# Layer 0's edges of a two-layer graph network: one sorted list, or two lists, the second sorted beside the first one's edges

**Profile.** How to read it: one execution, slowest core, us unless ns; L and a number is a source line. 1 busy time by engine, 2 the same in 40 slices (tenths; PEclk the granted TensorE clock), 3 DMA queues, 4 the chain that set the end, 5 groups by cost and what they waited for, 6 DMA issues and landing times. The chain is left out here.

```text
span 5005.5 us, 70270 instructions
## 1 busy us (share of the span) xinstructions
PE 3443.0 (69%) x14438; PEld 2105.0 (42%) x14438; DVE 2739.6 (55%) x6173; ACT 1091.1 (22%) x2533; POOL 3258.2 (65%) x3466
## 2 busy tenths in 40 slices
PE   2511388888888888888858766666666666666644
PEld 1511144444444444444447644444444444444433
DVE  8899766666666666666634333333333333333337
ACT  1300011111111111111125422222222222222223
POOL 0000377777777777777757477777777777777765
PEclk9755699999999999999989888888888888888865
DMA  3100277777777777777744355555555555555534
GB/s 88 37 0 0 96 262 262 262 262 262 263 263 263 263 263 263 263 263 262 263 146 143 120 154 163 157 156 158 157 155 157 159 158 159 153 158 161 157 112 120
DMA packets 393031, 896.55 MB, mean 179 GB/s; under 512 B 88092, under 2 KB 127428, under 8 KB 392868
## 3 DMA queue, kind: packets, MB, share of 16 engines
q1 hardware_dynamic: 221300, 554.54, 30.0%
q0 software_dynamic: 112896, 237.98, 18.4%
q10 hardware_dynamic: 58800, 103.64, 6.2%
HBM read 356.27 MB, written 539.54 MB: 179 GB/s over the span
## 5 line engine op out<-in xcount | busy, mean ns | idle before, releaser
L648 POOL DMA_INDIRECT e_rows<-h_dram,e_staged x1564 | 1481.5, 947 | 1041.8 <-DVE e_staged L641 642.2
L648 POOL DMA_INDIRECT e_rows<-message_dram,e_staged x1564 | 1476.3, 944 | 524.3 <-issue 443.8
L744 DVE SCALAR_TENSOR_TENSOR e_best<-e_best,mask,e_z 128x512 f32<-128x512 f32 x1564 | 1168.8, 747 | 646.6 <-PE e_z L702 466.6
L702 PE MATMUL e_z<-fc_w,e_hT 128*128 128x512 f32 x3128 | 1408.6, 593 | 0.0
L914 PE MATMUL e_z<-e_rows,ident_wide 128*128 128x512 f32 x782 | 525.1, 759 | 520.5 <-DMA e_rows<-message_dram,e_staged 520.0
L702 PEld LDWEIGHTS e_z<-fc_w,e_hT 128*128 128x128 f32 x3128 | 564.4, 190 | 562.6 <-issue 463.9
L641 DVE COPY e_staged<-index 128x4 int32 (+1 forms) x784 | 164.1, 210 | 985.2 <-PE e_z L917 979.8
L974 DVE SCALAR_TENSOR_TENSOR e_total<-e_total,mask,e_message 128x128 f32<-128x128 f32 x1564 | 542.4, 347 | 270.7 <-ACT e_message L944 98.3
L724 ACT COPY e_hT<-e_turned 128x512 f32<-128x512 f32 x391 | 228.8, 585 | 1994.2 <-PE e_turned L694 1810.5
L917 PEld LDWEIGHTS e_z<-wm_attr,e_attrT 128*128 128x128 f32 x3128 | 497.0, 226 | 246.8 <-issue 246.8
L917 PE MATMUL e_z<-wm_attr,e_attrT 128*128 128x128 f32 x3128 | 489.7, 308 | 0.0
(11 more groups left out here) (181 smaller groups left out, 2297.2 us busy)
## 6 DMA issues: line engine op xcount, KB each, us to landing
best_dram<-e_best SPq DMA_DIRECT2D x782, 512.0 KB, 3.4
result_dram<-e_total ACTq DMA_DIRECT2D x391, 256.0 KB
e_attr<-in_edge_attr_dram SPq DMA_DIRECT2D x391, 224.0 KB
e_rows<-h_dram,e_staged POOLq DMA_INDIRECT x1564
e_rows<-message_dram,e_staged POOLq DMA_INDIRECT x1564
e_attr<-in_edge_attr_dram SPq DMA_DIRECT2D x391, 30.0 KB
h_dram<-h SPq DMA_DIRECT2D x14, 448.0 KB, 3.0
message_dram<-between_message SPq DMA_DIRECT2D x14, 448.0 KB
```

Of the source, the lines that this page charges most:

```text
L648: pool.indirect_dma_start(rows[:, ch, j, :], None, table, bass.IndirectOffsetOnAxis(staged[:, ch, j:j + 1], 0)).then_inc(landed[ch], 16)
L702: mm = pe.matmul(z[j][:], hT[:, k, j, :], mem.fc_w[:], start=True, stop=True).then_inc(z_ready[j], 1)
L744: dve.scalar_tensor_tensor(best[:, ch, :, j, :], state, mem.mask[0][:, bass.ds(column(r, ch, j, 1), 1)], z[j][:].rearrange("p (i h) -> p i ...
```

**Old kernel.**

| | before |
|---|---|
| median of 3 runs | 5012.72 us (5012.39 to 5012.86) |
| profiled execution, own time | 5007.29 us |
| its span | 5005.5 us |
| PE, DVE, ACT, POOL busy | 69%, 55%, 22%, 65% |
| up to 581 us (sort, tables): DVE, PE busy | 516.86, 150.94 us |
| 581 to 2536 us (edges of layer 0): PE, DVE, POOL busy | 1709.19, 1303.19, 1470.31 us |
| 2536 to 2805 us (join, nodes between the layers): PE, DVE, POOL busy | 185.34, 95.81, 186.34 us |
| behind 2805 us (mostly layer 1): PE, DVE, POOL busy | 1397.54, 823.69, 1588.84 us |

**Computes.**

```python
h = maximum(layernorm(x), 0)
# layer 0
agg = segment_max(relu(h[dst] @ fc_w + fc_b), src)      # 512 wide
agg = maximum(agg, 0)
x = x + concat([h, agg], 1) @ weights_matrix
h = maximum(layernorm(x), 0)
# layer 1
msg = relu(concat([h[src], edge_attr], 1) @ W_msg + b_msg)
mean = segment_sum(msg, dst) / maximum(counts, 1)
u = concat([h, mean], 1) @ W_upd + b_upd
out = x + relu(layernorm(u) * gamma + beta + h)
```

**Modification.** Layer 0's edges become two lists, of 784 and 780 columns, each sorted by itself in 128 rows of 1024 keys. The first is sorted ahead of the edges. The second is sorted beside the groups of the first: VectorE's sort is cut into portions (a compare step, or the emptying of a transposed bank), one ahead of each group's scans, and two in every third of the first 47 groups. The run tables of all three lists (the third is layer 1's) are made in such portions too. The searches, now 196 of two spans, all lie in groups 182 to 387. The statistics of the first layer norm move from VectorE to ScalarE. The edge stage of layer 0 and the stage between the layers have no loops any more, gathers take their indices from the table itself, and each group is stored by one transfer. Runs of both lists are joined in one phase. Between the layers each node gathers one full row of each list, and VectorE takes the larger.

```diff
-ROW = 2048
+ROW = 1024
...
+        first, second = 784, 780
+        self.lists = (EdgeList(0, 0, P * first, first, 2), EdgeList(1, P * first, edges - P * first, second, 2),
+                      EdgeList(BY_DST, 0, edges, first + second, 4))
+        self.columns = first + second
...
+    def compare(stride, mirrored=False, last=False):
+        nonlocal n, step
+        low, high = halves(keys[step % 2], stride, mirrored)
+        low_to, high_to = halves(keys[(step + 1) % 2], stride, mirrored)
+        step += 1
+        reach(dve, of.compared, n)
+        if last:
+            g = low.shape[1] // 2
+            for part in (slice(0, g), slice(g, 2 * g)):
+                dve.tensor_tensor(low_to[:, part], low[:, part], high[:, part], ALU.min).then_inc(of.merged, 1)
+                dve.tensor_tensor(high_to[:, part], low[:, part], high[:, part], ALU.max).then_inc(of.merged, 1)
+            return
+        dve.tensor_tensor(low_to, low, high, ALU.min).then_inc(of.compared, 1)
+        dve.tensor_tensor(high_to, low, high, ALU.max).then_inc(of.compared, 1)
+        n += 2
...
+    def empty(q, m, signed):
+        dve.wait_ge(of.turned, QUARTERS * turns + q + 1)
+        to = keys[(step + 1) % 2][:, q * GROUP:(q + 1) * GROUP]
+        bank = of.banks[q % len(of.banks)]
+        if signed:
+            dve.tensor_tensor(to.rearrange("p (b r) -> p b r", r=P), bank[:].rearrange("p (b r) -> p b r", r=P),
+                              of.mem.flip[:, m:m + 1, :].to_broadcast([P, 4, P]), ALU.mult).then_inc(of.emptied, 1)
+        else:
+            dve.tensor_copy(to, bank[:]).then_inc(of.emptied, 1)
...
+    for level in range(1, ROW_LEVELS + 1):
+        compare(1 << (level - 1), mirrored=True)
+        yield
+        for j in range(level - 2, -1, -1):
+            compare(1 << j, last=(level == ROW_LEVELS and j == 0))
+            yield
+    for m in range(1, MERGES + 1):
+        for strides, signed in ((m, True), (ROW_LEVELS, False)):
+            empty(0, m, signed)
+            yield
+            empty(1, m, signed)
+            turns += 1
+            step += 1
+            dve.wait_ge(of.emptied, QUARTERS * turns)
+            for j in range(strides - 1, -1, -1):
+                compare(1 << j, last=j == 0)
+                yield
...
+def turn_keys(of, pe):
+    steps, turns = ROW_LEVELS * (ROW_LEVELS + 1) // 2, 0
+    def turn(q):
+        pe.wait_ge(of.merged, 4 * turns + 2 * q + 2)
+        if len(of.banks) == 1:
+            reach(pe, of.emptied, QUARTERS * turns + q)
+        bank = of.banks[q % len(of.banks)]
+        for b in range(4):
+            c = (q * 4 + b) * P
+            t = pe.transpose(bank[:, b * P:(b + 1) * P], of.keys[steps % 2][:, c:c + P], of.mem.ident)
+        t.then_inc(of.turned, 1)
+    for _ in range(steps - 1):
+        yield False
+    for m in range(1, MERGES + 1):
+        for strides in (m, ROW_LEVELS):
+            turn(0)
+            yield False
+            turn(1)
+            steps += 1 + strides
+            turns += 1
+            yield True
+            for _ in range(strides - 1):
+                yield False
+    yield False
+LAST_MERGED = 4 * 2 * MERGES + 4
+SORT_PORTIONS = ROW_LEVELS * (ROW_LEVELS + 1) // 2 + 2 * MERGES + MERGES * (MERGES + 1) // 2 + MERGES * ROW_LEVELS
...
+def fill_run_tables(of, dve):
+    mem, edges, seg = of.mem, of.edges, of.by_segment
+    n, T, keep = edges.n, edges.columns, edges.n == BY_DST
+    length, goes_on, whole, joined, run_value = (of.scratch.small[:, k:k + 1] for k in range(5))
+    same = of.scratch.difference[:, 0:T]
+    steps = of.steps
+    dve.tensor_scalar(same, seg[:], seg[:, 0:1], None, ALU.is_equal).then_inc(steps, 1)
+    dve.wait_ge(steps, 1)
+    dve.reduce_sum(length, same, axis=mybir.AxisListType.X).then_inc(steps, 1)
...
+            def measure(b):
+                at = slice(b * BATCH, (b + 1) * BATCH)
+                if b in first_in_part:
+                    part = first_in_part[b]
+                    act.wait_ge(x_landed[part], 32 if part == 2 else 16)
+                for t in range(BATCH):
+                    x_tile, column = tile_of(b, t)
+                    act.activation(junk[:, 0, t, :], x_tile, ACT.Identity, accum_out=total[:, column]
+                                   ).then_inc(totalled, 1)
...
+            units_after, turns, b = (1, 1, 2, 2, 2, 2, 1), 0, 4
+            assert b + sum(units_after) == batches + 1
+            for turned_all in turn_keys(of, pe):
+                if turned_all:
+                    turns += 1
+                    if turns % 2 == 0:
+                        for _ in range(units_after[turns // 2 - 1]):
+                            nodes(b)
+                            b += 1
...
+            for portion, _ in enumerate(sort_keys(of, dve)):
+                if portion % 10 == 4 and 1 <= portion // 10 <= batches:
+                    scale_and_shift(portion // 10 - 1)
...
+SORT_ROUNDS = 47
+def between_groups(s, g):
+    return 2 if g < SORT_ROUNDS and g % 3 == 2 else 1
...
+def searches(s):
+    first, second = s.lists[0], s.lists[1]
+    tiles = [(first, t) for t in range(s.tiles)] + [(second, t) for t in range(s.tiles)]
+    at, k = {}, 0
+    start, left = 182, len(tiles) - k
+    groups = s.groups - 2 - start
+    for i in range(left):
+        at[start + i * groups // left] = (*tiles[k], k)
+        k += 1
+    assert len(at) == len(tiles)
+    return at
...
+            for g in range(s.groups):
+                ch, (edges, c) = g % CH, column_of(g)
+                if g == first.groups:
+                    pool.wait_ge(index_made, 1)
+                reach(pool, h_turned[ch], g // CH)
                 for j in range(J):
+                    pool.indirect_dma_start(rows[:, ch, j, :], None, mem.h_dram,
+                                            bass.IndirectOffsetOnAxis(mem.index[edges.n][:, c + j:c + j + 1], 0)
+                                            ).then_inc(landed[ch], 16)
...
+        def beside_on_vector(dve):
+            yield from fill_run_tables(tables[0], dve)
+            yield from make_keys(sort, dve)
+            yield from sort_keys(sort, dve)
+            yield
+            yield
+            yield from unpack(sort, dve, unpacked, index_made, segments_made, mask_made)
+            yield
+            yield from fill_run_tables(tables[1], dve)
+            dst_given, keep = mem.segments[BY_DST], mem.mask[BY_DST]
+            dve.tensor_copy(dst_given[:], dst_given[:].bitcast(I32)).then_inc(dst_made, 1)
+            yield
+            dve.wait_ge(dst_made, 1)
+            dve.tensor_tensor(keep[:, 1:], dst_given[:, 1:], dst_given[:, 0:s.columns - 1], ALU.is_equal)
+            dve.memset(keep[:, 0:1], 0.0)
+            yield
+            yield from fill_run_tables(tables[2], dve)
...
+            work = beside_on_vector(dve)
+            for g in range(s.groups):
+                for _ in range(between_groups(s, g)):
+                    next(work, None)
+                if g in searched:
+                    edges, t, k = searched[g]
+                    compare_heads(search, dve, edges, t, k)
+                scan(g)
+                if g == first.groups - 1:
+                    dve.wait_ge(scanned, first.columns)
+                    dve.tensor_copy(mem.final[0][:], best[:, g % CH, J - 1, :]).then_inc(kept, 1)
+            assert next(work, "done") == "done"
...
+            def expand(g):
+                k = g % 2
+                pe.wait_ge(hT_ready[k], g // 2 + 1)
+                for j in range(J):
+                    reach(pe, scanned, (g - 1) * J + (j + 1))
+                    pe.matmul(z[j][:], hT[:, k, j, :], mem.fc_w[:], start=True, stop=True).then_inc(z_ready[j], 1)
+                    if j == 1:
+                        for _ in range(between_groups(s, g)):
+                            next(work, None)
+            for g in range(s.groups):
+                turn(g)
+                if g:
+                    expand(g - 1)
+                if g - 1 in searched:
+                    edges, t, k = searched[g - 1]
+                    select_span(search, pe, edges, k)
+            expand(s.groups - 1)
...
+                sp.dma_start(run_rows(mem.best_dram[edges.n][0:edges.rows, :], edges.columns)[:, c * H:(c + J) * H],
+                             best[:, ch].rearrange("p j h -> p (j h)")).then_inc(stored[ch], 16)
+                if g == sorted_beside:
+                    store_keys(sort, sp)
+                if g == sorted_beside + 1:
+                    load_sorted(sort, sp)
...
+            for n in numbers:
+                pool.indirect_dma_start(ends[n][:], None, tables[n],
+                                        bass.IndirectOffsetOnAxis(mem.first_end[n][:], 0)).then_inc(fetched[n], 16)
...
+            for tile in range(s.tiles):
+                t = tile % BATCH
+                reach(pool, best_turned, tile - BATCH + 1)
+                for n in range(2):
```

(335 more changed lines are left out.)

993 lines of the change are left out of this document (379 added, 614 removed).

**Effect.** Run time went down by 5.4%.

| | before | after |
|---|---|---|
| median | 5012.79 us | 4740.41 us (4740.01 to 4741.49) |
| ratio, 95% interval | | 0.9455 (0.9439 to 0.9472) |
| span of the profiled execution | 5005.5 us | 4739.6 us |

The change makes the kernel 272 us faster, 5.45%.

A forecast was written before the change was run, and what follows sets the result against it. GpSimd's gathers were taken to bound the edges. From 5012.7 us, 272 for an earlier first gather came off, 95 for gathers held by the added work was added, and 10 for the node stage came off: about 4825 us, range 4765 to 4895.

The forecast's parts named there:

- The edges are bound by GpSimd, and VectorE's free time nearly hides the second sort: Layer 0's edges: GpSimd takes 5.0 us per group of four gathers, leaving VectorE some 1.6 us free for 1.2 us portions.
- Each portion of the sort (one of its steps, run ahead of a group's scans) holds the gathers by 0.45 us: Edges: some 180 portions of second sort and tables delay GpSimd's gathers by an estimated 0.45 us each, 85 us.
- double portions cost 10 us more: Edges: groups that run two portions were charged 10 us on top of the 85 us.
- this term of the sum, 95 us: Edges: the total charge for work added beside the gathers, 85 us for portions and 10 us for groups with two.
- a gather of 2.13 us: Kernel before: a gather under VectorE work with both inputs from SBUF was read as 2.13 us instead of 0.944.
- The double portions and the denser searches fit: Edges: searches doubled in the second half stay under GpSimd's 5.0 us a group; groups with two portions cost 10 us.
- The first gather leaves at 295 us: Before the edges: the halved sort and removed statistics and tables bring the first gather from 567.64 to 295 us, gaining 272.
- The step of 1.3 us: First sort: a compare step on 512 columns takes about 1.3 us against 2.4; 153 steps take 199 us instead of 410.
- The stage between the layers gives back 10 us: Node stage behind the edges: 196 gathers of twice the bytes, starts per tile and 98 added merges, 10 us less in sum.
- The strongest way to a slower kernel, 5030 us: Edges lengthen by 300 us if portions hold gathers for their whole 1.25 us and TensorE or VectorE waits; slower: chance 0.04.
- The third term: Node stage behind layer 0's edges: 10 us less in sum.

**Why the prediction had the way right and the time 85 us too long.**

The main cause of the gain is that a whole sort of 128 rows of 1024 keys left the time in which nothing else of the edges could run and went into time that VectorE had free beside GpSimd. With that one sort put back ahead of the edges, and all the rest of the change kept, the kernel took 4950.42 us: hiding it is worth 210 us of the 272, and all the rest together some 61 us, 5011.77 less 4950.42. The traces put this rest down to the statistics of the layer norm, which ScalarE now does (28 us), and to a shorter start of the sort and a shorter way from it to the first gather (27 and 14 us); no run takes these apart. Splitting the list saves nothing by itself: the first sort takes 243 us and the second, put ahead of the groups, kept GpSimd waiting for 247, together 490, while the one sort before took 507 us with the 28 us of statistics in it, 479 without. That takes 11 of these 28, 27 and 14 us back.

- *The edges are bound by GpSimd, and VectorE's free time nearly hides the second sort.* Right. Beside the sort GpSimd's only idle time was the 0.30 us of issue behind each gather. With the sort left out the kernel took 4701.41 us, so 243 us of work cost 39 us where it was put.

- *Each portion of the sort (one of its steps, run ahead of a group's scans) holds the gathers by 0.45 us, 85 us in all, and double portions cost 10 us more.* That the sort holds gathers was right, the size was not: this term of the sum, 95 us, measured 42 us between the first gather and the last. That is about 0.23 us for each of some 180 portions (180 at 0.45 us are 81 us, not 85). From the sort's first compare to its last, 136 gathers were lengthened. Each of them started inside a compare, an operation with two inputs from SBUF, and ended 0.82 us behind the end of one: a start at 632.42 inside a compare from 632.32 to 633.00 cost 0.46 us, the mean was 0.30 us, the sum 41 us. The compares here last 0.69 us, and the emptying of a bank, which reads PSUM, held no gather. So the price goes with what is left of one operation, not with the time that VectorE works.

The estimate rested on a gather of 2.13 us in the kernel before, read as one under operations with two inputs from SBUF. That reading was wrong in part. An operation of that kind, of 1.37 us, ended at 568.16; the gather ended at 569.77, 0.13 us behind the end of a TENSOR_SCALAR with one input, the first line here. The next gather met operations with one input only, and it too was long:

```profile
568.67 0.97 DVE L295 TENSOR_SCALAR e_low<-e_difference 128x1564 int32<-128x1564 int32 x1
569.68 0.97 DVE L297 TENSOR_SCALAR e_difference<-e_difference 128x1564 int32<-128x1564 int32 x1
570.07 1.59 POOL L648 DMA_INDIRECT e_rows<-h_dram,e_staged  x1 [0.30 <-issue]
570.57 0.97 DVE L299 CAST span_steps<-e_low 128x1564 bf16<-128x1564 int32 x1
```

So some operations with one input seem to lengthen gathers as well. No run here singles them out, and the compares of the sort are not of that kind.

- *The double portions and the denser searches fit.* Right for the searches: between 1260 and 2200 us, where they run, gathers took 944 ns and GpSimd never waited longer than the 0.3 us of issue. The double portions had no cost of their own that can be seen: with the second input taken from PSUM, all portions kept their place and the kernel took 4702.99 us, as with no sort (4701.41).

- *The first gather leaves at 295 us.* Too late by 32 us; it left at 263.34 us, and this is the other term that was mis-sized, 304 us gained instead of 272. The step of 1.3 us was right (243 us for 153 steps and 14 turns, the transposes of all keys). After 199 us of steps and 46 us of turns, the prediction kept 50 us for the start, the store and load of the keys and waits on TensorE's node work. The start took 9.5 us and the way from the last compare to the first gather 10.7 us against 24.6 before. VectorE stood behind TensorE's node work twice, for 3.24 and 5.68 us, and both lie within the 243 us. So 20 us were needed instead of 50.

- *The stage between the layers gives back 10 us.* Not there: between the last gather of the edges and the last of that stage the sum is +1.6 us. From there to the end it is -5.3 us, about as much as two executions of the kernel before differ (5007 and 5013 us); but all four traces of the new kernel and its variants have 2182 to 2184 us there, against 2189 in the one trace before, and the cause is not shown. GpSimd's gathers bound that stage before and after. They no longer stop for the copy of their indices (0.70 us at each of 13 batch changes, 9 us), and they grew from 961 to 1016 ns (196 times 55 ns, 11 us). Most of that, 9.6 us, lies in gathers that start inside one of the 98 maxima of two gathered rows, which again read both inputs from SBUF. The prediction named the maxima, but gave their hold on the gathers no price.

- *The strongest way to a slower kernel, 5030 us*: it needed every portion to hold the gathers for its whole 1.25 us, and waits between TensorE and VectorE that reach GpSimd. Neither was seen: no gather was held by the sort beyond the end of one operation, by 0.53 us at most, and beside the sort GpSimd waited only for its own issue.

The two misses, 53 us and 32 us, both point the same way and make up the 85 us. The third term, 10 us forecast and 3.7 measured, points the other way, by about as much as the traced execution of the kernel before is shorter than its median (5007.29 against 5012.79 us).

The Trainium skill, SBUF — State Buffer, section Who interferes with whom, says that a VectorE instruction with two SBUF inputs contends with a GpSimd instruction that reads SBUF, and that one with at most one such input, outside the two-port modes, does not. The runs agree for the compares: 1009 ns a gather with both inputs in SBUF, 944 ns with one in PSUM.

**What to carry to other kernels.**

Where one engine sets the pace with long instructions of its own, as GpSimd does here at 1.25 us a gather, serial work of another engine can be cut into portions of about the time that this engine has free beside them; here 243 us cost 39 when placed that way. Price such work by its hold on the engine that sets the pace (which operands its operations read, and how long a single one lasts), not by its busy time: with one operand in PSUM as many operations of the same length cost nothing that can be seen. And take the price from a row with the same kind and length of operation.

**What the runs showed of the hardware that was not expected.**

A gather that starts inside a compare is held to the end of one such operation, and not by the next one behind it: the gather of 632.42 started inside a compare that ended at 633.00, another began at 632.92, and the gather took 1.40 us, 0.46 us more than 944 ns. VectorE in its turn is hardly held by gathers in flight: the compare takes 689 ns beside them and 690 ns in the sort before, with none, and the longest beside them takes 0.76 us. The Trainium skill, SBUF — State Buffer, section SBUF: two separate sides, says that whichever of the two starts first keeps the shared ports for its whole instruction; for compares that meet a gather of 944 ns in flight these lengths do not show that, and the measurement decides.
